# Three graph layers and a routed feed-forward: two destination tiles built before the first layer's units, GpSimd adding all self loops

## The chip, the cores and the metric

The kernel runs on one core of one Trainium2 chip. The metric is device time of one execution in microseconds (us). Engines: TensorE (PE, its weight loads PEld), VectorE (DVE), ScalarE (ACT), GpSimd (POOL), and SyncE (SP), which issues most transfers. Each takes its instructions in order and waits at semaphores.

## The reference, cut to what matters

A layer norm, three graph convolutions with self loops over 6250 nodes of 256 features and 200,000 edges sorted by destination, a residual, and then a feed-forward on the best-scored half of the nodes:

```python
def _gcn_conv(x, W, b, src, dst, norm, num_nodes):
    h = x @ W
    msg = h[src] * norm[:, None]          # norm = dinv[src] * dinv[dst]
    agg = jax.ops.segment_sum(msg, dst, num_segments=num_nodes)
    return agg + b
h = relu(_gcn_conv(layernorm(x), W1, ...)); h = relu(_gcn_conv(h, W2, ...)); x = x + _gcn_conv(h, W3, ...)
...
_, idx = jax.lax.top_k(weights, k)        # then gelu(sel @ w1 + b1) @ w2 + b2 on the selected rows
```

`src` and `dst` have a loop `(i, i)` appended for every node; the degree of a node counts its loop.

## The kernel before, in words

Nodes are cut into 49 tiles of 128 (`TILES`). For the first 34 destination tiles (32 of which the first two layers use) the kernel builds a dense matrix of edge counts and multiplies it with the features; the rest of the destination tiles are sparse, and for them GpSimd fetches single feature rows (`fetch_row`, L1436), which TensorE sums.

**A pair** is two steps of 128 edges each. For a step VectorE compares the edges' digits with a ramp and so writes two one-hot tables (`one_hots`, L711 once per pair of pairs, L714 once per pair), and TensorE multiplies them (`step`, L914), which counts edges for a window of 3 or 4 destinations. ScalarE copies groups of windows out of PSUM into the tile (`evac_group`, L1190 and L1194). There are 1011 pairs; tile 0 has pairs 0 to 139, tile 1 140 to 207, tile 2 208 to 255, tile 3 256 to 298. The one-hot tables form a ring of 8 pairs (`RING`): VectorE waits there for TensorE.

**A unit** is one matmul of 128x512 (L946): one block of a destination tile's counts times one source tile's features, as f16 high and low halves side by side. A dense tile has 49 units. Three built tiles stand in SBUF (`ASLOTS`); each is also written to DRAM (`store_tile`), and the later layers read it back (`fetch_tile`). Their first one goes into the space of the one-hot tables, so it waits for the last pair (`used`, `DSTEPS`).

**The order around the change** is written by hand. `SCAN` pairs run first, between the preparation (row statistics, first product, degrees). From then on the table `DUE` says how many units TensorE has to have issued after each pair: the units of tile n-1 stand among the pairs of tile n, shifted by 3 pairs (`SKEW`); from tile 24 on `units_until` lets the units run later, so that the pairs end sooner. Within the scan the degrees are settled at pair 104; from pair 107 (`LOW_AT`) ScalarE writes the high half (`high_first`) and VectorE the low half (`low_first`, L719) of each source tile, two of each per pair. The digits of the sparse edges (`digits`, L638 and L640) come at pair 70.

**The pass over surplus edges** (`spill`) is for edges that a window's quota leaves over. Its loop always runs once: GpSimd reads a table row, an edge and a feature row in turn, TensorE multiplies (L987), ScalarE copies, GpSimd adds to `extra`. `spill(-1)` does this for the degrees, `spill(0)` for the first layer. TensorE stands at the multiplication in its own order, after its unit 49 (`SPILL_AT`).

**Self loops:** GpSimd adds the identity to the diagonal block of each built tile (`add_loops`, L1444), and TensorE's first unit of the tile waits for it (`looped`). Tile 1 is the exception (`PE_LOOPS`): TensorE adds its own rows by a matmul with the identity (L945), and GpSimd adds the loops only later, for the stored copy. After the pass GpSimd fetches the first 16 rows (`GR`) and then adds loops where `LOOPS_AT` says.

Of the kernel before, what the change touches and what calls it, by code (L numbers as in the profile page):

```python
# [197 lines left out]
EASE = 24  # L198


def units_until(n):
    x = n if n <= EASE or not TWICE else EASE + (n - EASE) * (DENSE[0] - 1 - EASE) / (DENSE[0] - EASE)
    x = min(x, DENSE[0] - 1 + (0.3 if n > DENSE[0] else 0))
    t = int(x)
    whole = END[DENSE_Q[t - 1]] if t else 0
    return whole + int((x - t) * (END[DENSE_Q[t]] - whole))
# [16 lines left out]
SCAN = TILE_PAIR[1]  # L223
# [17 lines left out]
LOW_AT = DINV_AT + 3  # L241
SETTLED_OF = [max(b + 1 for b, cs in enumerate(BATCHES) if cs[0] < CHD and cs[0] <= min(2 * j + 1, DSTEPS - 1) // P) if j < SCAN else 0
# [5 lines left out]


PE_LOOPS = 1  # L250
# [52 lines left out]
LATER_CONSTANTS = 5  # L303
# [26 lines left out]
def graph(nc, ctx, space, gathered_in, ones, route, small, smalli, b1_sb, br_b, x, x_turned, dst_rows, dst_over, dst_last, edges, gw, gb, wr, br, b1, b2, pair_dram):  # L330
# [6 lines left out]
    def dram(name, shape, dt=F32):  # L337
# [17 lines left out]
              for i in range(2)]  # L355
# [4 lines left out]
    high16 = area_a[:, at:at + DEGS * 8].bitcast(F16).rearrange("p (s n) -> p s n", n=16)  # L360
    low8 = area_a[:, at + DEGS * 8:at + DEGS * 12].bitcast(F16).rearrange("p (s n) -> p s n", n=8)
    at += DEGS * 12
# [7 lines left out]
    whole_i, high_i = (area_g[:, at + i * DEGS:at + i * DEGS + DEGS].bitcast(I32) for i in range(2))  # L370
    high_s, low_s = (area_g[:, at + (2 + i) * DEGS:at + (2 + i) * DEGS + (DEGS + 1) // 2].bitcast(F16)[:, 0:DEGS]
                     for i in range(2))
# [78 lines left out]
    tile_base = sb("tile_base", [P, len(TILE_SPANS)])  # L451
# [19 lines left out]
    looped_late = sem("loops_added_late")  # L471
# [41 lines left out]
    with nc.Block() as block:  # L513
        @block.vector
        def _(dve):
# [116 lines left out]
            def digits():  # L632
                dve.wait_ge(settled, len(BATCHES))
                done(dve.tensor_copy(whole_i, key_s[:, DEG0:SSTEPS]))
                done(dve.tensor_scalar(high_i, whole_i, 3, None, ALU.arith_shift_right))
                done(dve.tensor_copy(high_s, high_i))
                done(dve.scalar_tensor_tensor(low_s, high_i, -8.0, key_s[:, DEG0:SSTEPS], ALU.mult, ALU.add))
# [1247 lines left out]
```

## Time and profile before

| | |
|---|---|
| times of three runs | 2116.92, 2120.76, 2127.13 us; median 2120.76 |
| the profiled execution | 2118.82 us, span 2117.1 us |
| TensorE busy | 1871.5 us (88% of the span) |
| GpSimd, VectorE, ScalarE busy | 1144.3, 1028.8, 529.4 us |
| mean granted clock of TensorE | 0.939 of full speed |

The span divides into the scan (up to about 202 us, pairs 0 to 139), the first layer's units among the remaining pairs (to 869 us), the rest of the first layer and layers two and three from stored tiles, and the feed-forward (the last 10%). TensorE is busy 15 to 24 us of each 25 us from 125 to 175 us, 9 from 175 to 200, 22 from 200 to 225, 7 from 225 to 250, and from 325 us on 23 to 25 in nearly every one. A waiting row names in brackets the idle time ahead of an instruction and what ended it.

### The profile page before, as it was taken

The numbers are of one execution on the slowest core, as the hardware profiler recorded it, in microseconds if no ns is written. First come the engines' busy times: TensorE is split into PE (matmuls) and PEld (weight loads), VectorE is DVE, ScalarE is ACT, GpSimd is POOL, SyncE is SP. The second block draws the span as 40 slices with busy tenths as digits, with TensorE's granted clock in tenths as the row PEclk, the third lists the DMA queues.
The fourth block names the chain that finished last, engine by engine and source line by source line (L and its number), as shares of the span: only waits on it lengthen the run. The fifth ranks groups of instructions, "written<-read, shape, count | busy, mean of one in ns | idle before, by whom it ended". The sixth has DMA issues, their size and how long they took to land. (4 is left out here: it accounts for less than half of the span.)

```text
span 2117.1 us, 28656 instructions
## 1 busy us (share of the span) xinstructions
PE 1871.5 (88%) x10097; PEld 1070.9 (51%) x10097; DVE 1028.8 (49%) x3205; ACT 529.4 (25%) x1126; POOL 1144.3 (54%) x1217
## 2 busy tenths in 40 slices
PE   6874689989999999888999999998999899828998
PEld 5762456656555566434545544443444344315666
DVE  7778688877666666322222212202555453572212
ACT  5814133334444455302111111100000000002110
POOL 5400555766676666035777777724777677304111
PEclk8965899999999999999999999999999999958999
DMA  7335644445556565655776676655888688454000
GB/s 259 97 124 189 214 151 162 156 146 186 178 183 201 196 204 194 248 185 165 230 247 225 229 246 225 223 183 177 287 292 287 212 301 293 130 191 124 21 15 24
DMA packets 166994, 402.11 MB, mean 190 GB/s; under 512 B 28651, under 2 KB 118945, under 8 KB 154056
## 3 DMA queue, kind: packets, MB, share of 16 engines
q1 hardware_dynamic: 109976, 255.74, 34.2%
q0 software_dynamic: 50592, 138.13, 21.1%
q10 hardware_dynamic: 6288, 6.42, 0.9%
q8 instruction: 84, 1.38, 0.3%
q14 instruction: 54, 0.44, 0.1%
HBM read 284.18 MB, written 116.01 MB: 189 GB/s over the span
## 5 line engine op out<-in xcount | busy, mean ns | idle before, releaser
L1436 POOL DMA_INDIRECT space_rows<-row_dram,src_s x947 | 952.7, 1006 | 391.6 <-issue 206.2
L946 PE MATMUL ag<-space_a,space_ring 128*128 128x512 f16 x2107 | 628.5, 382 | 15.8 <-POOL space_ring L1444 15.8
L914 PE MATMUL pw<-space_tables 128*128 128x147 f16 (+1 forms) x2022 | 330.1, 248 | 52.4 <-DVE space_tables L714 44.1
L958 PE MATMUL ag<-space_rows,hots 128*128 128x512 f16 x947 | 359.7, 380 | 5.6 <-DMA space_rows<-row_dram,src_s 4.1
L914 PEld LDWEIGHTS pw<-space_tables 128*128 128x128 f16 x2022 | 219.9, 116 | 237.9 <-DVE space_tables L714 67.0
L714 DVE TENSOR_TENSOR space_tables<-iota_two,space_tables 128x294 f16<-128x294 f16 (+1 forms) x1011 | 303.8, 333 | 0.0
L1190 ACT ACTIVATE space_ring<-pw 128x784 f16<-128x784 f32 (+1 forms) x257 | 220.4, 858 | 303.2 <-PE pw L914 299.3
L946 PEld LDWEIGHTS ag<-space_a,space_ring 128*128 128x128 f16 x2107 | 198.6, 97 | 118.7 <-issue 12.5
L711 DVE TENSOR_TENSOR space_tables<-iota_many,space_tables 128x512 f16<-128x512 f16 x506 | 214.2, 423 | 56.0 <-PE pw L914 53.6
L946 PE MATMUL pw<-space_b,space_ring 128*128 128x512 f16 x784 | 205.0, 382 | 8.8 <-DVE space_work L738 8.8
L946 PE MATMUL pw<-space_a,space_ring 128*128 128x512 f16 x686 | 172.5, 384 | 1.5 <-DVE space_b L738 1.5
L1200 ACT ACTIVATE space_work<-space_work,per_node 128x256 f32<-128x256 f32 x147 | 73.3, 503 | 315.2 <-DMA space_work<-extra 315.1
L958 PEld LDWEIGHTS ag<-space_rows,hots 128*128 128x128 f16 x947 | 107.4, 113 | 87.8 <-DMA space_rows<-row_dram,src_s 6.4
L743 DVE SCALAR_TENSOR_TENSOR space_a<-both,per_node,space_a 128x256 f16<-128x256 f32 x49 | 23.7, 484 | 233.2 <-ACT space_a L1214 233.2
L946 PEld LDWEIGHTS pw<-space_b,space_ring 128*128 128x128 f16 x784 | 77.1, 98 | 93.4 <-DVE space_work L738 9.3
L1208 ACT ACTIVATE space_work<-both,gb_sb 128x128 f32<-128x128 f32 x196 | 61.4, 365 | 249.9 <-PE both L964 249.8
L946 PEld LDWEIGHTS pw<-space_a,space_ring 128*128 128x128 f16 x686 | 67.6, 99 | 83.2 <-issue 4.2
L753 DVE TENSOR_TENSOR hots<-iota_many,key_s 128x512 f16<-128x512 f16 x238 | 105.8, 461 | 1.5
L1444 POOL TENSOR_TENSOR space_ring<-space_ring,ident 128x128 f16<-128x128 f16 x34 | 23.0, 678 | 153.4 <-ACT space_ring L1194 91.7
L946 PE MATMUL ag<-space_b,space_ring 128*128 128x512 f16 x392 | 103.5, 379 | 0.1
L972 PE MATMUL both<-gw_sb,space_work 128*128 128x256 f32 x392 | 101.9, 383 | 0.0
L1778 POOL DMA_INDIRECT out<-space_a,space_rows x24 | 23.4, 973 | 140.3 <-DVE space_a L1740 139.6
(350 smaller groups left out, 1904.0 us busy)
## 6 DMA issues: line engine op xcount, KB each, us to landing
space_ring<-adj SPq DMA_DIRECT2D x49, 1568.0 KB, 7.5
adj<-space_ring SPq DMA_DIRECT2D x34, 1568.0 KB, 6.1
space_tables<-adj SPq DMA_DIRECT2D x17, 1568.0 KB, 7.6
space_work<-extra SPq DMA_DIRECT2D x147, 128.0 KB
space_rows<-row_dram,src_s POOLq DMA_INDIRECT x947, 3.8
extra<-hots SPq DMA_DIRECT2D x2, 6272.0 KB, 31.6
space_b<-in_x_turned SPq DMA_DIRECT2D x7, 896.0 KB, 13.6
space_a<-in_x SPq DMA_DIRECT2D x7, 896.0 KB, 5.3
```

Of the source, the lines that this page charges most:

```text
L711: dve.tensor_tensor(olo[:, r // 2], iota_many[:], slo[:, 2 * j:2 * j + 4].unsqueeze(1).broadcast_to([P, P, 4]), ALU.is_equal)
L714: dve.tensor_tensor(ohi[:, r, 0:n], iota_two[:, 0:n], key[:, 2 * j:2 * j + 2].unsqueeze(1).broadcast_to([P, n, 2]), ALU.is_equal).then_inc ...
L743: dve.scalar_tensor_tensor(hh[l][:, t, D:2 * D], ph[:, 0:D], factor[:, l, t:t + 1], hh[l][:, t, 0:D], ALU.mult, ALU.subtract).then_inc(lo_ ...
L753: dve.tensor_tensor(hots_area[:, n % (HOTS // 4)], iota_many[:], key_s[:, s:s + 4].unsqueeze(1).broadcast_to([P, P, 4]), ALU.is_equal).the ...
L914: pe.matmul(pw[v % 2][:, half, at_c:at_c + n], olo[:, j % RING // 2, :, j % 2 * 2 + i], ohi[:, j % RING, 0:n, i], start=s == FIRST[w], sto ...
L946: mm = pe.matmul(bank(q), a[:, k, :], hh[l][:, k, :], start=i == 0 and not own, stop=i == TILES - 1)
L958: pe.matmul(bank(q), hots_area[:, hot_at, :, g - SPOT_GROUPS[SPOT_GROUP_OF[g]][0]], slots[g % GR], start=False, stop=i == n).then_inc(g_us ...
L972: mm = pe.matmul(ph[:, 0:D], fresh[:, q % 2, f, :], gw_sb[:, l, f, :], start=f == 0, stop=f == HALVES - 1)
L1190: act.activation(target[:, :, d:d + n].rearrange("p s (h d) -> p s h d", h=2), pw[v % 2][:, :, 0:n // 2 * TILES].rearrange("p h (d s) -> p ...
L1200: act.activation(ep[:, q % 2], ep[:, q % 2], ACT.Copy, scale=unfactor[:, l, t:t + 1]).then_inc(e_scaled, 1)
L1208: ins = act.activation(fresh[:, q % 2, f, :], px[:, f * P:(f + 1) * P], ACT.Relu, bias=gb_sb[:, l, f:f + 1])
L1436: pool.indirect_dma_start(slots[g % GR], None, row_dram[STEP_LAYER[g]], bass.IndirectOffsetOnAxis(src_s[:, s:s + 1], 0)).then_inc(g_in[g % ...
```

## The change

All tables below are recomputed from the new constants. `SCAN` becomes 208: the pairs of tile 1 run ahead of every unit too, and the units of tile n-2 stand among the pairs of tile n. The easing at the end goes. Low and high halves are written one per pair, up to pair 155. GpSimd adds the loops of tiles 0 and 1, then does the pass, then fetches 16 rows, and then adds the loops of tile 2 and on; TensorE adds none. The one-hots of the digits are laid out in groups of four, so that the innermost run has step one, as L711 has it; 49 small additions (`tile_base`, L649) become 16 at pair 25.

```diff
-EASE = 24
-def units_until(n):
...
+LEAD = 2
 def due_units():
     due = []
-    ends = [units_until(n) for n in range(TD)]
+    ends = [END[DENSE_Q[n - LEAD]] if n >= LEAD else 0 for n in range(TD)]
     for j in range(NPAIR):
         total = 0
-        for n in range(1, TD):
+        for n in range(LEAD, TD):
...
-SCAN = TILE_PAIR[1]
+SCAN = TILE_PAIR[LEAD]
+LOW_END = LOW_AT + TILES
-PE_LOOPS = 1
-LOOPS_AT = [START[DENSE_Q[n]] if n < DENSE[0] else DUE[TILE_PAIR[n + 1] - 1] for n in range(TD)]
-STORES = by_unit([END[PE_LOOPS] + 4 if n == PE_LOOPS else DUE[TILE_PAIR[n + 1] - 1] for n in range(TD)])
+LOOPS_AT = [START[DENSE_Q[max(n - 1, 0)]] + 45 if n < DENSE[0] else DUE[TILE_PAIR[n + 1] - 1] + 44 for n in range(TD)]
+STORES = by_unit([DUE[TILE_PAIR[n + 1] - 1] for n in range(TD)])
...
             def digits():
...
-                noted(dve.tensor_tensor(high16, iota16[:, 0:16].unsqueeze(1).broadcast_to([P, DEGS, 16]),
-                                        high_s.unsqueeze(2).broadcast_to([P, DEGS, 16]), ALU.is_equal))
-                noted(dve.tensor_tensor(low8, iota16[:, 0:8].unsqueeze(1).broadcast_to([P, DEGS, 8]),
-                                        low_s.unsqueeze(2).broadcast_to([P, DEGS, 8]), ALU.is_equal), "digits")
+                for one_hot, n, digit in ((high16, 16, high_s), (low8, 8, low_s)):
+                    noted(dve.tensor_tensor(one_hot, iota_many[:, 0:n].unsqueeze(1).broadcast_to([P, DEG4, n, 4]),
+                                            digit.rearrange("p (g i) -> p g i", i=4).unsqueeze(2).broadcast_to([P, DEG4, n, 4]),
+                                            ALU.is_equal), "digits")
...
                 if j >= LOW_AT:
-                    n = -(-TILES // (SCAN - LOW_AT))
+                    n = -(-TILES // (LOW_END - LOW_AT))
...
-                        if l == 0 and t == PE_LOOPS:
-                            pe.wait_ge(evac, PER_TILE * (t + 1))
-                        elif l == 0:
-                            pe.wait_ge(looped, t + (t < PE_LOOPS))
+                        if l == 0:
+                            pe.wait_ge(looped, t + 1)
...
-            add_loops(0)
+            for lead in range(LEAD):
+                add_loops(lead)
             pool.wait_ge(rows_out[0], 16 * GROUPS)
             pool.wait_ge(stored_0, 16)
             spill(0)
-            add_loops(PE_LOOPS + 1)
-            add_loops(PE_LOOPS)
-            n_looped = PE_LOOPS + 2
+            n_looped = LEAD
             for g in range(LAYER_STEP[1]):
                 while n_looped < TD and LOOPS_AT[n_looped] <= (STEP_UNIT[g - GR] + 40 if g >= GR else LOOPS_AT[1]):
                     add_loops(n_looped)
```

In GpSimd's order, around the first layer's pass, stood before (L1396 begins the pass, L1429 ends it, L1436 fetches rows; each L1444 adds the loops of one tile, the first here tile 0's, the next two tile 2's and tile 1's):

```order
L1444 TENSOR_TENSOR space_ring<-space_ring,ident 128x128
L1396 COPY space_rows<-part_f 128x1
...
L1429 TENSOR_SCALAR space_rows<-space_rows 128x1
...
L1444 TENSOR_TENSOR space_ring<-space_ring,ident 128x128 x2
L1436 DMA space_rows<-row_dram,src_s 128x512 x16
L1444 TENSOR_TENSOR space_ring<-space_ring,ident 128x128 x2
```

Now stands (L1433 is the loops, L1387 and L1420 the ends of the pass, L1427 the fetches):

```order
L1433 TENSOR_TENSOR space_ring<-space_ring,ident 128x128 x2
L1387 COPY space_rows<-part_f 128x1
...
L1420 TENSOR_SCALAR space_rows<-space_rows 128x1
...
L1427 DMA space_rows<-row_dram,src_s 128x512 x16
L1433 TENSOR_TENSOR space_ring<-space_ring,ident 128x128 x4
```

The loops of tile 1 have moved ahead of the pass, and those of tile 2 behind the 16 fetches.

In TensorE's order, where it stands for the pass, was before (`more_hot` is the pass's semaphore; 196 columns are tables of tile 2, L945 the own loops of tile 1):

```order
L946 MATMUL ag<-space_a,space_ring 128x512 [waits low_first]
...
L987 MATMUL both<-space_rows 128x512 [waits more_hot]
...
L914 MATMUL pw<-space_tables 128x196 [waits hot]
L914 MATMUL pw<-space_tables 128x196
L945 MATMUL ag<-space_a,ident 128x512 [waits evac]
```

Now, with the tables of tile 3 (147 columns) around it:

```order
L935 MATMUL ag<-space_a,space_ring 128x512 [waits low_first] x2
...
L976 MATMUL both<-space_rows 128x512 [waits more_hot]
...
L908 MATMUL pw<-space_tables 128x147 [waits hot]
L908 MATMUL pw<-space_tables 128x147
L935 MATMUL ag<-space_a,space_ring 128x512 [waits loops_added]
```

The pass still stands behind unit 49, but a tile of pairs later, and the tile after it waits for GpSimd.

At the end of the first layer TensorE had, from the last pair to the first unit of layer two (which waits for `a_in3`, the read-back):

```order
L914 MATMUL pw<-space_tables 128x196
L958 MATMUL ag<-space_rows,hots 128x512 [waits spot,g_in5]
L946 MATMUL ag<-space_a,space_ring 128x512 x2
...
L972 MATMUL both<-gw_sb,space_work 128x256 [waits low,relued]
...
L946 MATMUL ag<-space_a,space_ring 128x512 x12
L964 MATMUL both<-ident,space_work 128x128 [waits low,summed]
...
L946 MATMUL ag<-space_a,space_ring 128x512 x14
...
L946 MATMUL pw<-space_b,space_tables 128x512 [waits low,a_in3]
```

And now:

```order
L908 MATMUL pw<-space_tables 128x196
L935 MATMUL ag<-space_a,space_ring 128x512 x11
L961 MATMUL both<-gw_sb,space_work 128x256 [waits low,relued]
...
L935 MATMUL ag<-space_a,space_ring 128x512 x4
L935 MATMUL pw<-space_b,space_tables 128x512 [waits low,a_in3]
```

Of 45 units (40 of L946, 5 of L958), one turn (L964) and two products (L972) between the two, 15 units and one product are left; the others now stand ahead of the last pair.

## Rows read from the trace of the kernel before

**Rows 1.** Waits of PE, 300-500 us, then 500-700: total, times, longest.

```profile
PE ag L946 <- POOL space_ring L1444: 6.8, 4, 5.1
...
PE ag L946 <- POOL space_ring L1444: 2.7, 4, 1.2
```

**Rows 2.** Timeline of PE: start, us, line, op, shape, idle before it.

```profile
250.17 0.58 PE L987 MATMUL both<-space_rows 128*128 128x512 f16 x1 [17.57 <-POOLq L1384]
...
277.09 0.61 PE L946 MATMUL ag<-space_a,space_ring 128*128 128x512 f16 x1 [3.89 <-POOL space_ring L1444]
```

**Rows 3.** Timeline of POOL over the second pass; L1436 the fetches, L1444 self loops.

```profile
214.15 20.39 POOL L1403 TENSOR_TENSOR space_rows<-space_rows 128x1 f32<-128x1 f32 x1 [5.49 <-DMA space_rows<-tab_dram,space_rows]
...
245.97 0.18 POOL L1412 CAST space_rows<-space_rows 128x1 int32<-128x1 f32 x1 [0.17 <-POOL space_rows L1411]
...
261.23 14.46 POOL L1428 TENSOR_SCALAR space_rows<-space_rows 128x1 f32<-128x1 f32 x1 [2.35 <-DMA extra<-space_rows]
...
277.57 1.06 POOL L1436 DMA_INDIRECT space_rows<-row_dram,src_s  x1 [0.15 <-issue]
...
300.41 0.44 POOL L1444 TENSOR_TENSOR space_ring<-space_ring,ident 128x128 f16<-128x128 f16 x1
```

**Rows 4.** Windows: span, busy PE, PEld, DVE, ACT, POOL; clock, DMA share, GB/s.

```profile
214.15:234.50 20.35, 17.20 (x132) 10.40 (x130) 20.35 (x77) 5.20 (x7) 20.35 (x1) 1.00 1.04 347
261.23:275.60 14.37, 11.98 (x90) 7.98 (x87) 14.37 (x51) 4.12 (x5) 14.37 (x1) 1.00 0.00 0
```

**Rows 5.** Timeline of PE: the last pair of tables, and layer two's first unit.

```profile
869.12 0.34 PE L914 MATMUL pw<-space_tables 128*128 128x196 f16 x2
...
886.76 3.60 PE L946 MATMUL pw<-space_b,space_tables 128*128 128x512 f16 x8 [5.64 <-DMA space_tables<-adj]
```

**Rows 6.** Timeline of SP: the read-back of the first tile.

```profile
874.36 0.94 SPq L1542 DMA_DIRECT2D space_tables<-adj  x1
```

**Rows 7.** Timeline of DVE at the digits.

```profile
109.30 4.94 DVE L638 TENSOR_TENSOR space_a<-iota,space_rows 128x4592 f16<-128x4592 f16 x1
114.15 2.54 DVE L640 TENSOR_TENSOR space_a<-iota,space_rows 128x2296 f16<-128x2296 f16 x1
116.61 0.42 DVE L711 TENSOR_TENSOR space_tables<-iota_many,space_tables 128x512 f16<-128x512 f16 x1
```

**Rows 8.** Timeline of PE at the digits.

```profile
117.31 0.44 PE L914 MATMUL pw<-space_tables 128*128 128x147 f16 x2 [11.25 <-DVE space_tables L714]
```

**Rows 9.** Timeline of DVE: low halves (L719) between tables, then tables alone.

```profile
165.13 0.88 DVE L719 SCALAR_TENSOR_TENSOR space_a<-space_b,per_node,space_a 128x256 f16<-128x256 f32 x2
165.92 0.30 DVE L714 TENSOR_TENSOR space_tables<-iota_two,space_tables 128x294 f16<-128x294 f16 x1
...
176.40 0.88 DVE L719 SCALAR_TENSOR_TENSOR space_a<-space_b,per_node,space_a 128x256 f16<-128x256 f32 x2 [1.74 <-ACT space_a L1175]
...
198.53 0.41 DVE L711 TENSOR_TENSOR space_tables<-iota_many,space_tables 128x512 f16<-128x512 f16 x1
...
199.31 0.41 DVE L711 TENSOR_TENSOR space_tables<-iota_many,space_tables 128x512 f16<-128x512 f16 x1
```

**Rows 10.** Timeline of PE: a unit, a pair, a unit.

```profile
211.93 0.38 PE L946 MATMUL ag<-space_a,space_ring 128*128 128x512 f16 x1
212.15 0.30 PE L914 MATMUL pw<-space_tables 128*128 128x147 f16 x2
212.28 0.38 PE L946 MATMUL ag<-space_a,space_ring 128*128 128x512 f16 x1
```

**Rows 11.** Timeline of POOL over the first pass (degrees).

```profile
82.30 0.33 POOL L1396 COPY space_rows<-part_f 128x1 f32<-128x1 f32 x1
...
87.86 0.44 POOL L1403 TENSOR_TENSOR space_rows<-space_rows 128x1 f32<-128x1 f32 x1 [2.59 <-DMA space_rows<-tab_dram,space_rows]
...
95.73 0.28 POOL L1412 CAST space_rows<-space_rows 128x1 int32<-128x1 f32 x1 [0.17 <-POOL space_rows L1411]
...
155.89 0.25 POOL L1428 TENSOR_SCALAR space_rows<-space_rows 128x1 f32<-128x1 f32 x1 [7.36 <-DMA deg_dram<-space_rows]
```

More of the change, by code:

```diff
@@ L369, in graph @@
     at = 11 * D
-    whole_i, high_i = (area_g[:, at + i * DEGS:at + i * DEGS + DEGS].bitcast(I32) for i in range(2))
-    high_s, low_s = (area_g[:, at + (2 + i) * DEGS:at + (2 + i) * DEGS + (DEGS + 1) // 2].bitcast(F16)[:, 0:DEGS]
-                     for i in range(2))
+    whole_i, high_i = (area_g[:, at + i * 4 * DEG4:at + (i + 1) * 4 * DEG4].bitcast(I32) for i in range(2))
+    high_s, low_s = (area_g[:, at + (8 + 2 * i) * DEG4:at + (10 + 2 * i) * DEG4].bitcast(F16) for i in range(2))
     slots = [area_g[:, i * D:i * D + D].bitcast(F16) for i in range(GR)]
@@ L647, in hot_tiles, with tile_bases @@
                 for i in range(first, last_one):
-                    c, t = TILE_SPANS[i]
-                    noted(dve.tensor_scalar(tile_base[:, i:i + 1], step_base[:, c, 0:1], float(W - 1 - P * t), None, ALU.add))
-                dve.wait_ge(c_dve, steps["all"])
-                for i in range(first, last_one):
                     noted(dve.tensor_scalar(tile_hot[:, i], iota16[:, 0:P + 4], tile_base[:, i:i + 1], None, ALU.is_equal),
                           f"hot tile {i}")
+            def tile_bases():
+                for c in range(CHD):
+                    mine = [i for i, (e, t) in enumerate(TILE_SPANS) if e == c]
+                    a, b, t = mine[0], mine[-1] + 1, TILE_SPANS[mine[0]][1]
+                    noted(dve.tensor_scalar(tile_base[:, a:b], tile_at[:, t:t + b - a], step_base[:, c, 0:1], None, ALU.add),
+                          "bases")
             def step_masks():
@@ L942, in unit @@
                             pe.wait_ge(lo_s, (l - 1) * TILES + i + 1)
-                    own = l == 0 and t == PE_LOOPS
-                    if own and i == 0:
-                        pe.matmul(bank(q), ident16[:], hh[l][:, t, :], start=True, stop=False)
-                    mm = pe.matmul(bank(q), a[:, k, :], hh[l][:, k, :], start=i == 0 and not own, stop=i == TILES - 1)
+                    mm = pe.matmul(bank(q), a[:, k, :], hh[l][:, k, :], start=i == 0, stop=i == TILES - 1)
                     if i == TILES - 1:
@@ L1087, in _ @@
                     for s in range(SFIRST[i], SFIRST[i + 1]):
-                        mm = pe.matmul(sparse_degrees[:, i * 8:i * 8 + 8], high16[:, s - DEG0, :], low8[:, s - DEG0, :],
+                        four, nth = (s - DEG0) // 4, (s - DEG0) % 4
+                        mm = pe.matmul(sparse_degrees[:, i * 8:i * 8 + 8], high16[:, four, :, nth], low8[:, four, :, nth],
                                        start=s == SFIRST[i], stop=s == SFIRST[i + 1] - 1, skip_group_check=True)
@@ L1298, in _ @@
                 if j >= LOW_AT:
-                    per = -(-TILES // (SCAN - LOW_AT))
+                    per = -(-TILES // (LOW_END - LOW_AT))
                     if j == LOW_AT:
@@ L1440, in add_loops @@
                 pool.wait_ge(evac, PER_TILE * (n + 1))
-                if n == PE_LOOPS:
-                    pool.wait_ge(agg_d, n + 1)
                 a = tiles16[n % ASLOTS][:, n, :]
-                pool.tensor_tensor(a, a, ident16[:], ALU.add).then_inc(looped_late if n == PE_LOOPS else looped, 1)
+                pool.tensor_tensor(a, a, ident16[:], ALU.add).then_inc(looped, 1)
             pool.wait_ge(tab_out, 16)
             spill(-1)
-            add_loops(0)
+            for lead in range(LEAD):
+                add_loops(lead)
             pool.wait_ge(rows_out[0], 16 * GROUPS)
```

29 lines of the change are left out of this document (12 added, 17 removed).

## The prediction

> **What bounds the kernel now.** I read the page's busy table first: TensorE is busy 88% of the span, so what counts is where it is not. The waits of TensorE name three places. At 250.17 us it ends 17.6 us of idle time in front of the surplus pass, and at 277.09 another 3.9 us in front of tile 2's first unit, which waits for GpSimd's self loop [rows 2]. After 300 us such waits for self loops add up to 6.8 + 2.7 = 9.5 us [rows 1]. And the first unit of layer two waits 5.6 us for the read-back of its tile [rows 5]. The rest of the first layer is bound by TensorE.
>
> Behind the 17.6 us stands GpSimd, and its timeline shows why. A 1-element-per-partition addition of the pass starts at 214.15 and takes 20.4 us; a like instruction at 261.23 takes 14.5 us [rows 3], while the same two steps of the degree pass take 0.4 and 0.25 us [rows 11]. The windows of exactly these stretches show VectorE busy for all of them, 77 and 51 instructions without a gap [rows 4]: GpSimd's operand access does not get through while VectorE writes one-hot tables back to back. It goes on when the ring of 8 pairs is full, that is when TensorE stands. So TensorE waits for a pass that is released only by TensorE's standing still.
>
> **What the change costs and gives, step by step**, as a clock that is compared at one point: TensorE's unit 98 (first of tile 2), which before starts at 277.09.
>
> *Digits.* Two instructions, 109.30 to 116.61, 7.3 us [rows 7], and TensorE idles 11.25 us until the tables behind them are there [rows 8]: on the path. In the new layout they read like L711. From 0.42 us for 512 elements [rows 7] and 0.30 for 294 [rows 9], 0.55 ns an element and 0.14 fixed; 6912 elements make 4.1 us, so 3.2 us are saved. Bounds: nothing, if the shape with runs of four loses the rate, and 3.7. The 49 small additions saved at about 125 us are worth nothing, since TensorE is behind there; the 16 new ones at pair 25 fall before the digits' own wait for ScalarE.
>
> *Low halves.* A low half takes 0.395 us ((165.92 - 165.13)/2) and a pair of tables alone 0.39 ((199.31 - 198.53)/2) [rows 9]. Pairs 107 to 155 now have one each: 49 x 0.785 = 38.5 us. ScalarE copies windows in its order between two high halves, and VectorE then stands 1.74 us [rows 9]; by the program's window tables such copies end at pairs 114, 126, 138, 140 and 152, so 4 x 1.74 and one short one of 1.1: 8.1 us. Begun at 165.1 - 3.2 = 161.9, this ends at 208.5.
>
> *Tile 1's pairs alone.* 52 x 0.39 = 20.3 us, to 228.8. VectorE sets this; TensorE, with two matmuls a pair, waits for it. The first unit follows three pairs later, at 230.7. The copy of tile 1 ends at about 230.5, and GpSimd can then start on its loops. Tile 0's loops and the row stores are done by then.
>
> *Units of tile 0 among the pairs of tile 2.* Before, the 48 pairs of tile 2 with as many units went from 250.17 to 273.2 (277.09 less the 3.89 of idle time) [rows 2]; without the pass's own matmul 22.5 us. TensorE reaches the pass, behind unit 49, at 253.2.
>
> *The pass.* In these 22.5 us VectorE writes without a gap, as it did in the second window [rows 4]. So I take GpSimd to be held at the loops of tile 1 until TensorE stands and the ring is full: at most 8 x 0.39 = 3.1 us, taken as 2. Then 0.44 for the loops [rows 3], 13.7 to the end of the pass's preparation (82.30 to 96.01 in the degree pass) [rows 11], and 4.0 from there to TensorE (246.15 to 250.17) [rows 2, 3]. TensorE goes on at T = 253.2 + 2 + 0.4 + 17.7 = 273.3, after 20 us of waiting: the old wait of 17.6 stays, later in the order.
>
> *The loops of tile 2: the new wait.* GpSimd adds them after the end of the pass and 16 fetches. From T: 11.1 us to the pass's last step (250.17 to 261.23), 0.25 for it if it is not held, 1.1 to the first fetch, 22.8 for the fetches (277.57 to 300.41), 0.44 for the loops [rows 2, 3, 11]. That is T + 35.7 = 309.0. TensorE, with 43 pairs and 49 units of the next tile, needs 22.5 x 43/48 = 20.2 us, and waits 15.5 us. Queued behind it are all further units and pairs, and VectorE behind the ring.
>
> *Lag at that point.* Unit 98 starts 309.0 - 277.1 = 31.9 us later. TensorE has then 43 more pairs behind it than before, at 0.13 to 0.14 us each among units (212.15 to 212.28) [rows 10]: 6.0 us. The lag is 25.9 us.
>
> *After that.* The loops are added 45 units after the tile is built, so the 9.5 us of [rows 1] go: 16.4 us. The first copy of a tile now needs the slot of a tile that has just been used; a few tenths in some tiles, which I leave out.
>
> *The end of the layer.* The read-back waits for the last pair. From that pair (869.12) to the first unit (886.76) are 17.6 us [rows 5]; the chain in it, copy, loops, store, three small loads and the read-back, issued at 874.36 [rows 6], is the same. Before, 45 units, two products and a turn covered 12.0 us of it. Now 15 units at 0.22 [rows 10] and one product, half of the 2.1 us which the 45 units leave of the 12.0, cover 4.3. The wait grows from 5.6 to 13.3: 7.7 us.
>
> *Sum.* 25.9 - 9.5 + 7.7 = 24.1 us, on the profiled execution's 2118.8 us (which lies 1.9 below the median of the runs): 2143 us. Layers two and three and the feed-forward stay as they are.
>
> **A rule weighed against this.** In [rows 3, 4] one GpSimd instruction stood for 20.4 us while 77 VectorE instructions ran. The Trainium skill (SBUF — State Buffer, "Who interferes with whom") states that the shared ports are locked for one instruction, and that the other engine waits until that instruction ends. By that rule GpSimd waits one table, 0.4 us, the pass runs under tile 2's pairs, and the time is that of the second rival; the trace agrees that the two exclude each other and disagrees on how long.
>
> **Rivals.** *Held twice.* The last step of the pass is held too, as at 261.23, until TensorE stands for tile 2's loops and the ring is full: 22.2 us after T in place of 11.1. Then unit 98 comes at T + 46.8, and the time is 2154 us. For it: it happened before, in this place. Against: with tables of 147 columns TensorE needs 0.35 us for a unit and a pair, with every seventh pair a unit more 0.38, against VectorE's 0.39, so that small gaps are likely while the ring is nearly full.
>
> *Not held.* GpSimd finds gaps in VectorE's row of tables and does the loops and the pass under tile 2's pairs: 230.5 + 0.4 + 17.7 and 2.9 for the slower table row while the zeros are stored (5.49 against 2.59) [rows 3, 11] is 251.5, before TensorE comes at 253.2. The first wait falls to nothing, unit 98 comes at 253.2 + 35.7 = 288.9, the lag is 11.8 - 6.0 = 5.8, and the time 2118.8 + 5.8 - 9.5 + 7.7 = 2123: not slower. It decides from the point where the pass's first addition takes under 1 us. For it: TensorE's units are slow after a stand (0.61 us at 277.09 against 0.38 at 211.93 [rows 2, 10]), and VectorE may fill the ring in such a start. Against: VectorE comes from the scan with hardly a pair in hand.
>
> *Held in the middle.* In that slow start the loops and the first steps get through, and the first addition after the table row is held, as at 214.15. Then 8.2 (87.86 to 96.01) [rows 11] and 4.0 are left in place of 18.1: 2137 us.
>
> *The wait at the end covered.* If the read-back did not decide, 7.7 us less; with the pass not held, 2115 us. It does not reach what I call faster unless the loops of tile 2 also come early, for which GpSimd's order leaves no room.
>
> **How the numbers follow.** The forecast 0.42; held in the middle 0.20; held twice 0.18; not held 0.14; something that I do not see, and faster, 0.06. A difference of 0.5% (10.6 us) is about what a measurement tells here. The first three lie above 2131; of the middle case and the forecast I take 0.06 off for a larger gain in digits or a shorter second wait. So slower 0.74, same 0.19, faster 0.07. The range of 8 in 10 goes from 2119, just below "not held", to 2157, just above "held twice"; the forecast's own is 2137 to 2148, from the digits' bounds and the gap until the ring is full.
>
> **What would show it.** Right: a wait of TensorE of 12 to 21 us in front of the pass's matmul, at a unit after 250 us; a GpSimd instruction of 15 us or more that ends when VectorE stops; a second wait of 13 to 26 us in front of tile 2's first unit with GpSimd fetching rows all the while; no waits for self loops after that; about 13 us in front of layer two's first unit; the two digit instructions at about 2.7 and 1.4 us. Wrong: GpSimd's pass done before TensorE comes, no wait in front of tile 2, or a wait at layer two's start of 6 us or less.

## The result, and the profile after

The changed kernel takes 2146.05 us (median of 10 runs, 2140.25 to 2153.89) against 2121.50 us (10 runs) for the kernel before on the same chip: 1.0116 times as long, 95% interval 1.0100 to 1.0132, or 24.6 us slower. The profiled execution takes 2144.46 us, its span is 2142.7 us; TensorE is busy 1882.6 us, GpSimd 1140.1, VectorE 1026.7, ScalarE 529.0, and the mean granted clock is 0.931. One of the four executions of the run with a gap every fourth pair (below) took 7749.94 us at a granted clock of 0.242; without it the median of that run is 2085.91 us, not 2086.11.

Line numbers have moved: L908 is a pair's matmul, L935 a unit, L976 the pass's matmul, L1433 the self loops, L1427 the row fetches, L1419 and L1420 the last steps of the pass, L704 and L707 the tables. TensorE's timeline, at its first long wait, unit 98, a wait behind it, the last pair, and the first unit of layer two (start, us, then the idle time ahead in brackets):

```profile
275.51 0.58 PE L976 MATMUL both<-space_rows 128*128 128x512 f16 x1 [20.20 <-POOLq L1375]
...
316.97 0.61 PE L935 MATMUL ag<-space_a,space_ring 128*128 128x512 f16 x1 [20.83 <-POOL space_ring L1433]
...
329.25 0.43 PE L908 MATMUL pw<-space_tables 128*128 128x147 f16 x2 [4.47 <-DVE space_tables L707]
...
900.76 0.34 PE L908 MATMUL pw<-space_tables 128*128 128x196 f16 x2
...
916.90 3.33 PE L935 MATMUL pw<-space_b,space_tables 128*128 128x512 f16 x8 [11.70 <-DMA space_tables<-adj]
```

The 17.57 us ahead of the pass [rows 2] have become 20.20, the 3.89 at unit 98 have become 20.83, and the 5.64 at layer two [rows 5] 11.70. GpSimd's timeline over the same stretch shows what stood in front of the first two:

```profile
233.33 24.02 POOL L1433 TENSOR_TENSOR space_ring<-space_ring,ident 128x128 f16<-128x128 f16 x1 [35.08 <-ACT space_ring L1184]
...
286.22 8.76 POOL L1419 TENSOR_SCALAR space_rows<-space_rows 128x1 f32<-128x1 f32 x1 [1.79 <-DMA extra<-space_rows]
295.31 0.32 POOL L1420 TENSOR_SCALAR space_rows<-space_rows 128x1 f32<-128x1 f32 x1 [0.33 <-POOL space_rows L1419]
296.62 1.05 POOL L1427 DMA_INDIRECT space_rows<-row_dram,src_s  x1 [0.99 <-POOL space_rows L1420]
...
315.51 0.94 POOL L1427 DMA_INDIRECT space_rows<-row_dram,src_s  x1 [0.30 <-issue]
316.48 0.81 POOL L1433 TENSOR_TENSOR space_ring<-space_ring,ident 128x128 f16<-128x128 f16 x2
```

Tile 1's loops, 0.4 us of work, last 24.02 us; the pass can start only then. Its last step lasts 8.76 us, then come 16 fetches 1.25 us apart, and only then tile 2's loops. The windows of the two long instructions (span, then busy time of PE, PEld, DVE, ACT, POOL, clock, DMA share, GB/s):

```profile
233.33:257.35 24.02, 21.99 (x151) 14.75 (x149) 23.74 (x83) 6.59 (x8) 24.02 (x2) 0.92 0.98 343
...
286.22:294.98 8.76, 8.07 (x68) 5.37 (x66) 8.74 (x35) 3.79 (x5) 8.76 (x1) 1.00 0.01 2
```

VectorE is busy for practically all of both, as in [rows 4]: 83 and 35 instructions. It stopped at 257.07, when TensorE had stood for the pass since 255.3 and the ring was full, and the loops ended 0.28 us later, at 257.35. The second hold ended at 294.98, just behind the only place of that stretch where one table did not overlap the one before (294.90 to 294.91); TensorE had paused 0.69 us right before, for ScalarE's copy.

VectorE's timeline in the scan, where the digits should have given 3.2 us:

```profile
62.49 2.27 DVE L645 TENSOR_SCALAR tile_base<-tile_at,step_base 128x1 f32<-128x1 f32 x16
...
110.18 0.31 DVE L624 CAST space_rows<-key_s 128x288 int32<-128x288 f16 x1 [5.28 <-ACT moments L1144]
...
111.70 3.83 DVE L629 TENSOR_TENSOR space_a<-iota_many,space_rows 128x4608 f16<-128x4608 f16 x2
115.45 0.42 DVE L704 TENSOR_TENSOR space_tables<-iota_many,space_tables 128x512 f16<-128x512 f16 x1
```

The two digit instructions take 3.75 us together where they took 7.31 [rows 7], but they start 2.4 us later (111.70 against 109.30).

### The profile page after: what moved, and what is told of

Same layout as the page of the kernel before. It is cut to its first block and busy times, and to the rows that moved or that the text cites. A ratio compares the mean times of both kernels' runs of the same rounds, so it can differ in the third digit from the quotient of the medians.

```text
span 2142.7 us, 28689 instructions
## 1 busy us (share of the span) xinstructions
PE 1882.6 (88%) x10096; PEld 1072.5 (50%) x10096; DVE 1026.7 (48%) x3172; ACT 529.0 (25%) x1126; POOL 1140.1 (53%) x1218
## 5 line engine op out<-in xcount | busy, mean ns | idle before, releaser
L1427 POOL DMA_INDIRECT space_rows<-row_dram,src_s x947 | 954.3, 1008 | 438.9 <-issue 201.4
L935 PE MATMUL ag<-space_a,space_ring 128*128 128x512 f16 x2107 | 626.0, 382 | 20.8 <-POOL space_ring L1433 20.8
L908 PE MATMUL pw<-space_tables 128*128 128x147 f16 (+1 forms) x2022 | 336.7, 254 | 55.8 <-DVE space_tables L707 45.6
L908 PEld LDWEIGHTS pw<-space_tables 128*128 128x128 f16 x2022 | 217.7, 117 | 251.4 <-DVE space_tables L707 77.0
L707 DVE TENSOR_TENSOR space_tables<-iota_two,space_tables 128x294 f16<-128x294 f16 (+1 forms) x1011 | 306.4, 335 | 0.0
L935 PEld LDWEIGHTS ag<-space_a,space_ring 128*128 128x128 f16 x2107 | 199.5, 98 | 126.7 <-POOL space_ring L1433 21.0
L704 DVE TENSOR_TENSOR space_tables<-iota_many,space_tables 128x512 f16<-128x512 f16 x506 | 215.2, 425 | 78.1 <-PE pw L908 75.5
L935 PE MATMUL pw<-space_b,space_ring 128*128 128x512 f16 x784 | 204.3, 381 | 9.8 <-DVE space_work L731 9.8
L935 PE MATMUL pw<-space_a,space_ring 128*128 128x512 f16 x686 | 173.0, 385 | 0.0
L935 PEld LDWEIGHTS pw<-space_b,space_ring 128*128 128x128 f16 x784 | 77.1, 98 | 93.7 <-DVE space_work L731 10.3
L1433 POOL TENSOR_TENSOR space_ring<-space_ring,ident 128x128 f16<-128x128 f16 x34 | 41.5, 1223 | 148.5 <-ACT space_ring L1184 103.8
L935 PEld LDWEIGHTS pw<-space_a,space_ring 128*128 128x128 f16 x686 | 67.9, 99 | 81.7 <-issue 5.0
L935 PE MATMUL ag<-space_b,space_ring 128*128 128x512 f16 x392 | 103.5, 379 | 0.1
L729 DVE SCALAR_TENSOR_TENSOR space_work<-ag,per_node,space_work 128x256 f32<-128x256 f32 x78 | 37.6, 482 | 131.1 <-PE ag L947 65.8
```

The source lines that it names most:

```text
L704: dve.tensor_tensor(olo[:, r // 2], iota_many[:], slo[:, 2 * j:2 * j + 4].unsqueeze(1).broadcast_to([P, P, 4]), ALU.is_equal)
L707: dve.tensor_tensor(ohi[:, r, 0:n], iota_two[:, 0:n], key[:, 2 * j:2 * j + 2].unsqueeze(1).broadcast_to([P, n, 2]), ALU.is_equal).then_inc ...
L908: pe.matmul(pw[v % 2][:, half, at_c:at_c + n], olo[:, j % RING // 2, :, j % 2 * 2 + i], ohi[:, j % RING, 0:n, i], start=s == FIRST[w], sto ...
L935: mm = pe.matmul(bank(q), a[:, k, :], hh[l][:, k, :], start=i == 0, stop=i == TILES - 1)
L1427: pool.indirect_dma_start(slots[g % GR], None, row_dram[STEP_LAYER[g]], bass.IndirectOffsetOnAxis(src_s[:, s:s + 1], 0)).then_inc(g_in[g % ...
```

## The experiments

The theory: GpSimd's instructions that read their operands are shut out while VectorE writes tables without a gap, and what waits behind them on GpSimd arrives late. The rivals: GpSimd's own order and the latency of its transfers make TensorE wait; or the waits stand for work that is late anyway, so that taking them away gains nothing. All runs are compared with runs of the kernel before on the same chip (medians 2121 to 2124 us).

### Tile 2's loops ahead of the fetches (after)

```diff
-            n_looped = LEAD
+            add_loops(LEAD)
+            n_looped = LEAD + 1
             for g in range(LAYER_STEP[1]):
```

> The kernel after, with one edit: GpSimd adds tile 2's self loops right behind the pass, ahead of the 16 row fetches. If the second wait of TensorE (20.8 us in front of unit 98) is the 16 fetches standing ahead of the loops, it falls to 0 to 2 us, because the pass's last step ended at 295.3 in the kernel after and TensorE came at 296.1; unit 98 at about 296.5, time about 2126 us (2123 to 2129). If the held last step of the pass decides alone, that step ends only when TensorE stands and VectorE's ring is full, so 2 to 4 us of waiting are left, and the time is about 2129. If the fetches were needed early (rows for the sparse tiles come late and TensorE waits for them afterwards), the time stays at 2140 or above.

Measured: 2145.59 us, ratio 1.0100 (1.0067 to 1.0134). The second wait falls to 2.3 us, about as expected, but the time does not fall to the 2126 us that I gave: nothing is gained. GpSimd (the held last step of the pass, then the loops of tile 3), SyncE, ScalarE and TensorE:

```profile
285.05 10.32 POOL L1419 TENSOR_SCALAR space_rows<-space_rows 128x1 f32<-128x1 f32 x1 [1.79 <-DMA extra<-space_rows]
...
316.86 0.43 POOL L1433 TENSOR_TENSOR space_ring<-space_ring,ident 128x128 f16<-128x128 f16 x1
...
317.68 13.82 SPq L1536 DMA_DIRECT2D space_work<-extra  x4
...
323.62 0.51 ACT L1190 ACTIVATE space_work<-space_work,per_node 128x256 f32<-128x256 f32 x1 [24.65 <-DMA space_work<-extra]
...
325.85 0.44 PE L908 MATMUL pw<-space_tables 128*128 128x147 f16 x2 [23.90 <-DVE space_tables L707]
```

Unit 98 started at 296.8. Tile 3's loops still stood behind the 16 fetches. SyncE, which takes its instructions in order, stood at the store of tile 3 for them and so issued the first loads of `extra` at 317.7; ScalarE stood for these loads, VectorE for ScalarE, and TensorE for VectorE's tables: 23.9 us. The wait had only been passed on, along a chain through four engines.

### Both loops ahead of the fetches (after)

```diff
-            n_looped = LEAD
+            add_loops(LEAD)
+            add_loops(LEAD + 1)
+            n_looped = LEAD + 2
```

> The kernel after, with the self loops of tiles 2 and 3 both behind the pass and ahead of the 16 row fetches. In the run with tile 2's loops alone ahead, unit 98 came at 296.8 as expected, but a wait of 23.9 us followed at 325.9: tile 3's loops still stood behind the fetches (to 317.3), SyncE's store of tile 3 behind these loops, and the first loads of extra rows behind that store. If this chain is the cause, the loads leave at about 298, the wait shrinks to 2 to 5 us, and the time is about 2125 us (2121 to 2129). If instead the fetches delay something else, or the loads are slow for another reason, another wait of about 20 us follows: 2140 or above.

Measured: 2128.96 us, ratio 1.0030 (1.0007 to 1.0052): 17 us less than the kernel after, within the range. TensorE's waits for the pass, at unit 98, and behind it:

```profile
269.14 0.59 PE L976 MATMUL both<-space_rows 128*128 128x512 f16 x1 [13.98 <-POOLq L1375]
...
291.07 0.39 PE L935 MATMUL ag<-space_a,space_ring 128*128 128x512 f16 x1 [2.47 <-POOL space_ring L1433]
...
305.42 0.43 PE L908 MATMUL pw<-space_tables 128*128 128x147 f16 x2 [9.19 <-DVE space_tables L707]
```

The second wait is gone, of the third more is left than the 2 to 5 us that I gave. Layer two begins at 897.07, 19.8 us earlier than in the kernel after, but 6.2 us of that are not the edit's: in this execution tile 1's loops were held for 5.97 us only and the pass's addition for 9.32, so that TensorE waited 14.0 us for the pass. Nothing of the program differs up to there. So by these two executions the 16 fetches ahead of the two loops cost 13.6 us, and how long a hold lasts varies between executions of the same instructions.

### A gap in VectorE's row (after)

```diff
             def one_hots(j):
...
+                if 208 <= j < 300 and j % 2 == 0:
+                    dve.wait_ge(hot, j)
```

> The kernel after, with one wait added: at every second pair from 208 to 299 VectorE waits for the end of its own last table before it starts the next, which leaves it idle for some 0.03 us and costs some 0.11 us of overlap each time. If GpSimd is shut out because VectorE's instructions follow each other without a gap, each GpSimd step now waits at most 0.9 us: no POOL instruction of over 2 us between 230 and 300, the pass's preparation ready at about 258, the first wait 0 to 4 us in place of 20.2, unit 98 at about 294 in place of 317 (13 us of waiting for the fetches are left), time about 2123 us (2119 to 2128). If order and DMA latencies of GpSimd's own chain make TensorE wait, the waits stay and VectorE is slower by up to 5 us: 2146 to 2151. If a gap of 0.03 us is too short for GpSimd, the same: 2146 to 2151, with POOL instructions of 9 and 24 us.

Measured: 2126.86 us, ratio 1.0011 (0.9993 to 1.0029), 19 us less than the kernel after, from a wait that is added. GpSimd's loops of tile 1, and the last step of the pass (24.02 and 8.76 us in the kernel after):

```profile
232.71 0.52 POOL L1435 TENSOR_TENSOR space_ring<-space_ring,ident 128x128 f16<-128x128 f16 x1 [35.08 <-ACT space_ring L1186]
...
272.81 0.23 POOL L1421 TENSOR_SCALAR space_rows<-space_rows 128x1 f32<-128x1 f32 x1 [1.78 <-DMA extra<-space_rows]
```

TensorE waits 2.1 us for the pass, and 12.7 at unit 98 for the fetches (13 expected). The order of GpSimd's work and its transfers are the same as in the kernel after; the gap alone makes the difference. The rival of order and latency falls for the first wait; what is left of the second, behind the 16 fetches, is order.

### Without the pass (after, and before)

```diff
-            spill(0)
+            pool.sem_inc(overflowed, 1)
```

TensorE and ScalarE leave out their part of it too.

> The kernel after without the first layer's pass over surplus edges (on GpSimd, TensorE and ScalarE; for these inputs the pass adds zeros). It prices both waits together. If the pass held by VectorE and what is queued behind it are the loss, TensorE stands 1 to 4 us for tile 1's loops (until the ring is full), then 1 to 4 us at unit 98, which starts at 279 to 283 in place of 317: time about 2110 us (2106 to 2114). If the two waits hide other work that is late anyway, less than half of that comes through: 2128 or above.

> The kernel before without the first layer's pass (for these inputs it adds zeros). The waits of 17.6 and 3.9 us go, 2 to 3 us for tile 2's loops come in their place: time about 2102 us (2099 to 2106). With the run of the kernel after without the pass this tells what building two tiles ahead costs by itself: if the pass is the whole difference between the two kernels, both runs without it agree within 3 us; by the forecast's sum of what is left (5.8 for tile 1's pairs alone, 9.5 gained in later self loops, 7.7 lost at the read-back) the kernel after lies 4 to 10 us higher.

Measured: 2121.52 us for the kernel after (ratio 0.9985, 0.9961 to 1.0009) and 2102.32 us for the kernel before (0.9890, 0.9851 to 0.9929). The second came as expected. The first gained 24.5 us and not 36; its GpSimd rows show why:

```profile
233.64 24.80 POOL L1434 TENSOR_TENSOR space_ring<-space_ring,ident 128x128 f16<-128x128 f16 x1 [35.07 <-ACT space_ring L1185]
...
266.34 10.05 POOL L1428 DMA_INDIRECT space_rows<-row_dram,src_s  x1 [0.30 <-issue]
```

Even without a pass, tile 1's loops are shut out until TensorE stands, and one of the 16 fetches is held for 10.05 us, until VectorE paused for 0.37 us at 275.6; unit 98 waited 11.0 us. That fetches can be held as well I had not expected. The two kernels without the pass lie 19 us apart, above the 4 to 10 that I gave. I put the excess down to these 11 us; no run shows that by itself.

### The gap in the kernel before

```diff
             def one_hots(j):
...
+                if j >= 140 and j % 2 == 0:
+                    dve.wait_ge(hot, j)
```

> The kernel before, with one wait added: at every second pair from 140 on VectorE waits for the end of its own last table. If GpSimd is shut out by VectorE's unbroken row of tables there too, tile 0's loops (3.6 us at 202.3) take under 1 us, no POOL addition takes over 2 us, the pass is ready at about 230 to 234, its wait of 17.6 us falls to 0 to 4, tile 2's loops are early (3.9 gone), part of the 9.5 us of later self-loop waits goes, and 2 to 4 us are lost to slower tables: about 2100 us (2095 to 2106). If GpSimd's own chain of transfers makes TensorE wait, the waits stay and the time is 2122 to 2128.

Measured: 2101.19 us, ratio 0.9890 (0.9846 to 0.9934). The addition that took 20.39 us [rows 3] on GpSimd, and TensorE's multiplication of the pass, with no idle time in front of it (17.57 before [rows 2]):

```profile
210.89 0.19 POOL L1405 TENSOR_TENSOR space_rows<-space_rows 128x1 f32<-128x1 f32 x1 [5.52 <-DMA space_rows<-tab_dram,space_rows]
...
236.12 0.38 PE L989 MATMUL both<-space_rows 128*128 128x512 f16 x1
```

Behind 255 us only 2.7 us of waits for self loops are left, where [rows 1] and the 3.89 of [rows 2] are 13.4. So these, too, came from shutting out. The row fetches show the same. Of some 330 between 255 and 855 us, 17 take over 1.6 us in the kernel before, the longest this one, beside a row of tables without a gap until 458.42:

```profile
452.76 6.47 POOL L1436 DMA_INDIRECT space_rows<-row_dram,src_s  x1 [0.30 <-PE ag L958]
```

With a gap every second pair none takes over 1.25 us. The time fits the forecast, though a term of it was too small: in the run with a gap every eighth pair (below) two pairs of tables take 0.78 us without a gap, and eight pairs with one 3.31 (209.63 to 212.94), so a gap costs 0.19 us, not 0.11, and the 58 gaps over tiles 1 and 2 some 11 us, not 3.

### The gap, both loops first, and the additions moved (after); the gap and the digits (before)

Both have the 16 additions inside VectorE's wait for the row statistics:

```diff
                 if j == DIGITS_AT:
+                    tile_bases()
                     dve.wait_ge(moment, 16 * GROUPS)
                     digits()
```

> The kernel after with three edits: VectorE waits for its own last table at every second pair from 208 on, the loops of tiles 2 and 3 stand ahead of the 16 fetches, and the 16 additions of tile bases stand inside VectorE's wait for the row statistics instead of at pair 25. If shutting out and queueing are the two losses, the first wait is 0 to 5 us and the second 0 to 1: about 2110 us (2105 to 2115), so two tiles ahead cost nothing against the kernel before but are not better than it with the same wait (the kernel before with it: about 2100). In the scan the digits begin 2 us earlier than in the kernel after (107.8 in place of 110.2) if the 16 additions (2.27 us at 62.5) were what delayed them; if it was the layout or chance, they begin at about 110 again.

> The kernel before with VectorE's wait of the other run, and the new layout of the digits, with the 16 additions of tile bases inside VectorE's wait for the row statistics. If the digits are worth what their instructions save (3.6 us) once the 16 additions are out of the way, TensorE's tables behind the digits start at 113.7 in place of 117.3, the degrees' reciprocal at about 158.5 in place of 161.9 to 163.3, and the time lies 3 to 4 us under the run with the wait alone (about 2097). If the gain is eaten on the way to the degrees (the matmuls of counts, the degree pass), the reciprocal stays above 161 and the two runs agree within 1 us.

Measured: 2110.11 us for the first (ratio 0.9942, 0.9920 to 0.9963), 2094.18 us for the second (0.9854, 0.9811 to 0.9898). In the first, whose gaps begin at pair 208, TensorE waits 1.9 us for the pass and for no self loop up to layer two (0 to 5 and 0 to 1 expected). VectorE at the digits, then TensorE behind them and at the start of layer two, there:

```profile
107.87 0.31 DVE L624 CAST space_rows<-key_s 128x288 int32<-128x288 f16 x1 [3.14 <-ACT moments L1146]
...
113.84 0.44 PE L910 MATMUL pw<-space_tables 128*128 128x147 f16 x2 [7.66 <-DVE space_tables L709]
...
880.03 4.83 PE L937 MATMUL pw<-space_b,space_tables 128*128 128x512 f16 x12 [11.30 <-DMA space_tables<-adj]
```

and TensorE at the start of layer two in the second:

```profile
867.93 4.32 PE L953 MATMUL pw<-space_b,space_tables 128*128 128x512 f16 x12 [5.92 <-DMA space_tables<-adj]
```

The digits begin at 107.87 (110.18 in the kernel after): VectorE's wait for the statistics is 3.14 us in place of 5.28, with the 2.27 us of additions in it. In the four runs with the additions here, TensorE's tables behind the digits start at 113.8 to 114.3; in the five with them at pair 25 at 115.0 to 116.3; in the five with the old digits at 117.2 to 117.8. The degrees' reciprocal comes at 159.6, 161.2 and 162.2 us in the mean of these three groups, single runs up to 1.1 us from it. So the new layout is worth 2.6 us on the path, and the place of the 16 additions took 1.6 of them away. What the digits are worth in the total is not settled: the second run lies 7.0 us under the one with the gap alone by the medians, where I gave 3 to 4, but 3.5 by the spans, and layer two begins only 0.6 us earlier (868.57 there).

With the holds taken out of both kernels, two tiles ahead reach layer two 12.1 us later than one tile ahead (880.03 against 867.93), 5.4 of it at the read-back. By medians the two runs lie 16 us apart, by their spans (2107.1 and 2096.7) 10.

### Fewer gaps (before)

```diff
-                if j >= 140 and j % 2 == 0:
+                if j >= 140 and j % 8 == 0:
```

and the like with 4, 32 and again 8; the runs with 4 and the second with 8 have the new digits and the moved additions too.

> The kernel before with VectorE's wait for its own last table at every eighth pair from 140 on, instead of every second. If GpSimd gets in at a gap and only there, one operand-reading step for each gap, its small steps between 200 and 232 now last up to 8 pairs, 3.1 us, each; by the time TensorE reaches the pass (about 232) some 4 or 5 of the 12 steps are still to do, which go quickly once TensorE stands: a wait of 5 to 11 us in front of the pass in place of 17.6 (no gaps) and of none (a gap every second pair), time about 2107 us (2103 to 2114). If any gap sets GpSimd free for a longer while, or the gain came from VectorE's slower pace, the pass is ready in time, and the time is as with every second pair (2101) or lower.

> The fastest version so far (the kernel before with VectorE's wait at every second pair, the new digits, the 16 additions moved) with the wait at every fourth pair instead. VectorE's tables between 200 and 275 get faster by 0.11 us for each wait left out, some 3 us; GpSimd's 12 small steps ahead of the pass last up to 1.6 us in place of 0.8, about 5 us more, and the pass was ready some 9 us ahead of TensorE. If the cost of the gaps shows, the time falls by 1 to 3 us to about 2092; if it is hidden, 2094 again; if GpSimd gets in less well than one step a gap, a wait in front of the pass comes back and the time is 2098 or above.

> The kernel before with VectorE's wait for its own last table at every 32nd pair from 140 on, a gap about every 12.5 us. With a gap every eighth pair (3.3 us apart) GpSimd's steps that came 2 to 3 us behind a gap were held until the next one, and those that came earlier, or right behind another step, went through in 0.2 to 0.8 us without a gap. If a hold ends only at the next gap (or when VectorE stops), the steps that start a burst (after each of GpSimd's transfers) are now held up to 12.5 us: POOL instructions of 5 to 12 us between 205 and 235, a wait of 4 to 14 us in front of the pass, time about 2100 us (2092 to 2110). If one gap sets GpSimd free for good, or the waits in the kernel before came from something that any small shift removes, the time is as with every eighth pair: 2084 to 2090.

> The kernel before with VectorE's wait at every eighth pair from 140 on, the new digits, and the 16 additions inside VectorE's wait for the row statistics. The run with every eighth pair and the old digits took 2087.2 us, and with every fourth pair and the new digits 2086.1. If the digits give their 3 us here too, the time is about 2084 us (2081 to 2087); if gaps every eighth pair are too rare for the pass (a step of 128x256 was held 1.9 us there) and the digits' gain is used up by a wait, 2087 or above.

Measured: a gap every eighth pair 2087.19 us (ratio 0.9854, 0.9828 to 0.9881); every fourth, new digits, 2086.11 (0.9838, 0.9807 to 0.9869); every 32nd 2118.63 (0.9973, 0.9955 to 0.9991); every eighth, new digits, 2084.90 (0.9820, 0.9793 to 0.9846). The first missed my expectation by 20 us: a gap every 3.3 us serves the pass as well as one every second pair, and costs a quarter. So it is not VectorE's slower pace that helps. The run with every fourth pair gained more than I gave, too: it lies 8 us under that with every second pair and the same digits, not 1 to 3. GpSimd's steps with a gap every eighth pair, and between them the two rows of VectorE around a gap:

```profile
211.80 1.08 POOL L1405 TENSOR_TENSOR space_rows<-space_rows 128x1 f32<-128x1 f32 x1 [5.64 <-DMA space_rows<-tab_dram,space_rows]
...
212.31 0.52 DVE L716 TENSOR_TENSOR space_tables<-iota_two,space_tables 128x294 f16<-128x294 f16 x2
212.94 0.42 DVE L713 TENSOR_TENSOR space_tables<-iota_many,space_tables 128x512 f16<-128x512 f16 x1
...
221.47 0.38 POOL L1409 TENSOR_TENSOR space_rows<-space_rows 128x1 f32<-128x1 f32 x1 [0.19 <-POOL space_rows L1408]
```

The step at 211.80 came 2.2 us behind a gap and was held to 212.88, that is to the next gap (212.83 to 212.94). The step at 221.47 passed in 0.38 us with no gap near it (the gaps are at 219.5 and 222.8), beside VectorE's unbroken tables. So "one step for each gap" is wrong: for some time behind a gap, or behind a step that got through, others get through too. The run with a gap every 32nd pair shows the other side; GpSimd's addition, VectorE's rows around the gap, and TensorE's pass:

```profile
214.55 9.67 POOL L1405 TENSOR_TENSOR space_rows<-space_rows 128x1 f32<-128x1 f32 x1 [5.52 <-DMA space_rows<-tab_dram,space_rows]
...
223.62 0.54 DVE L716 TENSOR_TENSOR space_tables<-iota_two,space_tables 128x294 f16<-128x294 f16 x2
224.27 0.43 DVE L713 TENSOR_TENSOR space_tables<-iota_many,space_tables 128x512 f16<-128x512 f16 x1
...
244.46 0.59 PE L989 MATMUL both<-space_rows 128*128 128x512 f16 x1 [11.38 <-POOLq L1386]
```

The hold ends at 224.22 (214.55 + 9.67), inside the only gap of that stretch, 0.11 us long (224.16 to 224.27). That a held step is released by a gap is shown; why steps pass without one in the first microseconds behind it is open. The time of this run is 19 us above what I gave: 11.4 us of waiting in front of the pass were in the range, but I left out that the later self loops are held as well (20.5 us of such waits after 200 us, the longest 7.0).

The last run has the lowest median, 37.6 us below the kernel before on the same chip (2122.48) and 61 below the kernel after, but its executions (2083.43 to 2086.22 us) overlap those with a gap every fourth pair (from 2084.40 us), so the two cannot be told apart. Its wait in front of the pass:

```profile
230.91 0.59 PE L994 MATMUL both<-space_rows 128*128 128x512 f16 x1 [1.49 <-POOLq L1393]
```

## Why the prediction came out, and which steps did not

The time (2143 forecast, 2146.05 measured) and the two waits were right in kind; several terms were not. That the total came within 3 us is in part luck, as the misses cancel.

- **The pass held until TensorE stands: right.** The wait was 20.2 us (20 forecast), the pass's matmul at 275.5 (273.3). A gap in VectorE's row takes it down to 2.1 us, and away altogether in the kernel before; that is what proves the cause. How long the hold lasts varies: in the run with both loops first, whose code is the same up to there, it went as in the rival "held in the middle", with a wait of 14.0 us.
- **Tile 2's loops behind the fetches: the order right, the held last step wrong.** From the pass to unit 98 are 41.5 us and not 35.7. "0.25 for it if it is not held, 1.1 to the first fetch" failed: the last step was held for 8.76 us, most of the way to the rival "held twice" (11.1 us more than the forecast, chance 0.18). In the two runs that move loops ahead of the fetches it was held for 10.32 and 10.11 us. The prediction's ground against this, that "small gaps are likely while the ring is nearly full", failed: VectorE's tables followed each other without one from 286.22 to 294.90. The fetches took 19.9 us, not 22.8. The wait was 20.8 and not 15.5.
- **Digits: wrong.** The instructions saved 3.6 us (3.2 forecast), but the degrees' reciprocal came at 161.68 against 161.90, 0.2 us earlier. The step that failed is "the 16 new ones at pair 25 fall before the digits' own wait for ScalarE". VectorE's additions at 62.49 make TensorE wait for tables at 64.94 (1.02 us), and ScalarE, which copies TensorE's first products between its statistics, waits for TensorE at 68.11 (2.45 us). It stays behind, and its last statistics come at 109.84 in place of 107.43, so the digits' wait moved along (5.29 us before, 5.28 now) instead of absorbing 2.27 us. In the mean of the runs above the net gain is 1.0 us.
- **Low halves and tile 1's pairs alone:** unit 0 came at 234.46, not 230.7; 3.0 us of that are the digits.
- **The later self loops:** none was waited for after unit 98, as forecast. But the gaps do the same to the kernel before, so building two tiles ahead was not needed for these 9.5 us.
- **Not foreseen:** the 4.47 us at 329.25 (1.8 us in that place before), through the chain that the first experiment laid open.
- **The read-back:** 11.7 us, not 13.3, so 6.1 us lost and not 7.7. With 15 units and a product as the only cover this wait stays in every version with two tiles ahead (11.3 to 11.7), and was 5.6 to 6.3 in those with one.
- **The sum:** 39.9 us at unit 98, less 6.0 for pairs done earlier, less 9.5, plus 2.7 and 6.1, is 33.2 us. The first unit of layer two lies 30.1 us later than before (916.90 against 886.76), the end of the span 25.6. So 3.1 and 4.5 us came back in places that I did not settle, the second in layers two and three and the feed-forward, whose order is the same; 3.0 of these 4.5 are TensorE's busy time, 1104.73 against 1107.73 us for the same 4930 matmuls. The forecast, 8 us short at unit 98, came near the total only through these and the shorter read-back.

On the rule that was weighed: the Trainium skill (SBUF — State Buffer, "Who interferes with whom") has the shared ports locked for one instruction. Steps of 0.2 to 0.6 us beside tables in the run with a gap every eighth pair look like that; steps of 24.02, 20.39 and 9.67 us, across tens of tables, do not, and by measurement the rule's result, 2123 us, did not come. The time came near it only when VectorE was made to leave gaps (2126.86 us). The same section of the Trainium skill reports that `tensor_copy` on VectorE stalled DMAs and `tensor_tensor` did not, and gives a reason marked as inferred. The traces of this case do not agree: fetches that GpSimd issues took up to 10.05 us beside `tensor_tensor` tables; whether GpSimd was held at reading the row numbers or at writing descriptors, no run tells.

## What to carry to other kernels

A VectorE row of table after table kept GpSimd from its operands for up to 24.8 us here, and gaps of about 0.1 us put into that row were worth 19 us in the kernel after and 34 in the kernel before. In a like kernel, look for short instructions with long spans that end just when the other engine stops. Before moving a small step behind a queue of transfers, follow all that waits for it through every in-order queue, since removing the first wait may only show the next. And work that is put ahead of a wait is hidden only if the thing waited for does not itself wait for that work.

## What the runs showed of the hardware that I had not expected

- One gap of about 0.1 us in VectorE's tables releases a GpSimd step that has been held for up to 9.67 us. With gaps 3.3 us apart no step between 200 and 300 us took much over 2 us; without gaps steps were held for 24 us.
- GpSimd's indirect fetches, 0.95 us each beside the same tables most of the time, can be held as well: 10.05 us in the kernel after without the pass, up to 6.47 us in the kernel before, and not over 1.25 us with a gap every second pair.
- A VectorE wait for its own last table cost 0.19 us of its time.
